# Transformer layer on eight cores: first h tiles out of PSUM, weights in halves, first scores behind two K and two Q units

## The chip, the cores and the metric

One Trainium2 chip, all 8 cores. Every core runs the same program on one element of the batch and exchanges nothing with the others. The metric is the device time of the slowest core, in microseconds (us), as the median of the runs. TensorE (PE) multiplies matrices, VectorE (DVE), ScalarE (ACT) and GpSimd (POOL) work element by element, SyncE (SP) issues DMAs. DMAs that also convert f32 to bf16 are issued from POOL here.

## What is computed

One layer with adaptive layer norm, per core on x of 2048 x 1024:

```python
mod = (_silu(L0_c) @ L0_wmod).reshape(L0_c.shape[0], 6, 1, -1)
sa, ca, ga, sb, cb, gb = (mod[:, 0], mod[:, 1], mod[:, 2], mod[:, 3], mod[:, 4], mod[:, 5])
...
h = _layernorm(x, axis=-1) * (1 + ca) + sa
x = x + ga * _L0_attn_ref(h, L0_attn_wq, ...)
h = _layernorm(x, axis=-1) * (1 + cb) + sb
x = x + gb * _L0_ffn_ref(h, L0_ffn_gate_w, ...)
```

The attention has Q, K and V projections of h, 16 heads of 64, softmax and an output projection. The heads are cut out by a plain reshape of the 2048 x 1024 result, so a head is a block of 128 tokens: all that one block of 128 tokens needs for attention is its own Q, K and V. It is followed by x + and a layer norm. The feed-forward part mixes 8 experts of 1024 x 1024 with gate weights. All weights come as f32 from HBM.

## The kernel before, in words

**Tiling.** Tokens are cut into 16 tiles of 128 (`NT`), one head block h each. Two tiles make a group g, which shares its Q, K, V units. Attention is 512 steps n (`NSTEP`), 32 for each h: in a step, ScalarE takes one exponential over 128 x 1024 scores. Two steps make a slot m; 8 steps make a chunk, whose result VectorE normalises in `take_chunk`. Behind attention come the experts (`JOBS`).

**Units.** Everything else that TensorE does during attention is cut into units: ("K", g, j) is a quarter of the K projection of group g (16 matmuls of 256 columns), Q the same, ("V", g, j) a quarter of V (8 matmuls of 512 columns), ("T", g, j) the transposes of an h tile into hT, ("M", g, j) the sum over partitions that finishes half a row of mod. `FIRST` is the list of units that run before attention's first slot, `units_of(h)` gives those mixed into block h. `pace()` lays out how many of their matmuls follow each slot (`QUOTA`) and in which slot a unit ends (`ENDS`); VectorE empties a unit's PSUM bank once its step is past that slot. `bank(u)`: the units of `FIRST`, but for the last, take turns in six banks of the scores' tiles; all others share one bank, `MISC`, and each waits for the one before it to be emptied (`unit_free`).

**A slot** (loop in `tensor`): wait for the exponential of step 2m + 1, write the scores of steps 2m + 3 and 2m + 4, multiply the probabilities of steps 2m and 2m + 1 by V, then issue the slot's share of units. Scores of the first two chunks' kinds need Q (Qn) and its swapped copy Qx, which VectorE makes after Q1 and after Q3; the second chunk (from step 16, issued in slot 6) waits for the second pair of copies (`qx_done`).

**The start.** SP loads two tiles of x, then 16 tiles of wmod, eight for ca and eight for sa. VectorE takes the statistics of x, then adds each wmod tile, scaled by one column of silu(c), to a sum (`accumulate`, `acc_step`). The M units make the sum over partitions on TensorE and broadcast it by a matmul with ones. VectorE copies 1 + ca and sa out of PSUM to CAb and SAb, and makes h = ((x - mean) * CAb) * rstd + SAb in two passes a tile (`centre`, `scale`). TensorE transposes h, VectorE copies it to hT, and K0 to K3, Q0, Q1 run. Then come the scores of steps 0 to 2, dummy matmuls, V0, and attention's loop. Dummy matmuls (`awake`, on a bank nobody reads) stand where TensorE would otherwise wait.

**The weights** are queued by POOL, in program order, after the eleventh sum (line 416): wk whole, half of wq (output columns 0 to 511, all that Q0 and Q1 need), the halves of wv, the second half of wq, then the next wmod tiles. K0 waits for wk, Q0 and Q2 for the halves of wq, V0 and V1 for the halves of wv. SP waits for the first half of wq (line 286) before it issues the loads of x for tiles 2 and 3, and for wv's second half before it loads bo, gamma, beta and the residual tiles. VectorE takes the statistics of tiles 2 and 3 at step 1 and makes their h at steps 5 and 9 (`ln1_tile`), two passes each.

**Lines** named in the rows: 349 loads x, 382 and 388 load weights, 543 M, 557 T, 575 Q and K, 586 V, 649 and 651 scores, 668 the product with V, 678 dummies; on VectorE 792 and 796 the sums, 852 the copy to hT, 858 Q and K out of PSUM, 866 and 867 the Qx copies, 896 the chunk, 908 and 913 centre and scale; 505 the exponential.

## Time and profile before

| | |
|---|---|
| median of 3 runs | 1085.68 us (1085.65 to 1086.0) |
| span of the profiled execution, slowest core | 1081.4 us; cores 1074.6 to 1081.4 |
| its own total | not listed; the median less this span is 4.3 us |
| TensorE busy | 1021.1 us, 94% |
| VectorE busy | 651.7 us, 60% |
| ScalarE busy | 519.0 us, 48% |
| POOL busy | 99.6 us, 9% |
| chain that ended last | PE 82%, DMA 7%, DVE 3% |
| DMA share in the first five slices of 27 us | 0.6 to 0.9, then mostly 0.5 and less |

How to read it: busy shares are means over stages. The chain of waits goes back from the last instruction to what released it, so the share it gives to DMA is time in which a transfer was what everything waited for. The granted clock of TensorE is 1.0 at 2.4 GHz and 0.5 at 1.2 GHz, and a mean between them says how much of a stretch ran at either. The idle time in brackets behind a row of a timeline is what the engine waited just before it, with what ended the wait. Line numbers are those of the kernel before.

### The profile page before, as it was taken

To read this page: it belongs to the slowest core of one execution; us is meant where nothing else is said; L and a number is where in the kernel's file an instruction comes from. 1 tells how busy PE (TensorE), PEld (TensorE's weight loads), DVE (VectorE), ACT (ScalarE), POOL (GpSimd) and SP (SyncE) were. 2 spreads that over 40 slices of the span, in tenths; PEclk is the share of its full clock that TensorE was granted. 3 is DMA by queue.
4 is the path that set the end of the run, shared out by engine and by line. 5 is a ranking of instruction groups with operands and counts; after the bars stand their busy time and mean duration, and the time that the engine had idled before them with its cause. 6 is when DMAs were issued, how large, how long until landed. Compare 5 with 4: busy or idle time off the path is not lost.

```text
span 1081.4 us, 22515 instructions; the slowest of 8 cores (1074.6 to 1081.4 us)
## 1 busy us (share of the span) xinstructions
PE 1021.1 (94%) x9060; PEld 514.6 (48%) x9060; DVE 651.7 (60%) x829; ACT 519.0 (48%) x625; POOL 99.6 (9%) x137
## 2 busy tenths in 40 slices
PE   0889998899999999999998999999999999999998
PEld 0355645445555465555554444444444444444443
DVE  4645677656666667656446458435653334847976
ACT  1037977889999999999997960000000000000000
POOL 1200112100011110000111121011010100000000
PEclk9899999999999999999999999999999999999999
DMA  8996945453242522413366546554032222010033
GB/s 240 215 188 214 176 119 157 128 108 83 87 108 80 119 68 63 113 36 64 61 124 106 100 92 108 165 78 78 1 42 38 36 43 77 2 65 15 1 156 155
DMA packets 83192, 105.63 MB, mean 98 GB/s; under 512 B 51953, under 2 KB 56049, under 8 KB 83090
## 3 DMA queue, kind: packets, MB, share of 16 engines
q0 software_dynamic: 22272, 42.03, 21.6%
q1 hardware_dynamic: 57698, 62.15, 20.2%
q8 instruction: 73, 1.20, 0.5%
q10 hardware_dynamic: 3120, 0.01, 0.2%
q14 instruction: 29, 0.24, 0.1%
HBM read 101.90 MB, written 16.78 MB: 110 GB/s over the span
## 4 chain that ended last, share of the span: by engine, by line
PE 82%; DMA 7%; DVE 3%; DVEq 3%; issue 2%; ACT 1%; POOL 1%; ACTq 0%; SPq 0%; POOLq 0%
PE P L730 39%; PE P L668 12%; PE P L649 10%; PE P L575 9%; DMA wq_sb<-wq 4%; PE P L607 4%; PE P L586 4%; DMA mod<-wmod 2%; PE P L618 2%; ACT PT L505 1%; DVEq L912 1%; DVEq L895 1%; DVE mod L796 1%; PE P L611 1%; PE P L543 0%
## 5 line engine op out<-in xcount | busy, mean ns | idle before, releaser
L505 ACT ACTIVATE PT<-P 128x1024 bf16<-128x1024 f32 x512 | 492.1, 1024 | 100.2 <-PE P L651 88.7
L1095 DVE SCALAR_TENSOR_TENSOR facc<-P,wgate,facc 128x1024 bf16<-128x1024 f32 x88 | 112.9, 1283 | 139.0 <-PE P L730 137.6
L668 PEld LDWEIGHTS P<-Vt,PT 128*128 128x128 bf16 x4096 | 139.8, 98 | 118.2 <-issue 117.9
L668 PE MATMUL P<-Vt,PT 128*128 128x65 bf16 x4096 | 170.3, 194 | 9.2 <-DVE ct L896 8.6
L730 PE MATMUL P<-wv_sb,h2T 128*128 128x512 bf16 x512 | 112.1, 379 | 0.0
L730 PE MATMUL P<-wk_sb,h2T 128*128 128x512 bf16 x512 | 111.3, 379 | 0.0
L730 PE MATMUL P<-wo_sb,h2T 128*128 128x512 bf16 x512 | 110.8, 379 | 0.0
L730 PE MATMUL P<-wq_sb,h2T 128*128 128x512 bf16 x432 | 94.2, 379 | 0.0
L649 PE MATMUL P<-Qn,Kt 64*128 64x512 bf16 x256 | 82.4, 383 | 3.5 <-DVE Qx L867 1.9
L649 PE MATMUL P<-Qx,Kt 64*128 64x512 bf16 x256 | 82.2, 381 | 0.7 <-ACT PT L505 0.6
L651 PE MATMUL P<-Qx,Kt 64*128 64x512 bf16 x256 | 82.5, 383 | 0.0
L651 PE MATMUL P<-Qn,Kt 64*128 64x512 bf16 x256 | 82.2, 381 | 0.0
L730 PEld LDWEIGHTS P<-wv_sb,h2T 128*128 128x128 bf16 x512 | 49.4, 98 | 61.9 <-issue 3.4
L730 PEld LDWEIGHTS P<-wo_sb,h2T 128*128 128x128 bf16 x512 | 50.1, 98 | 60.4
L730 PEld LDWEIGHTS P<-wk_sb,h2T 128*128 128x128 bf16 x512 | 49.9, 98 | 59.7
L575 PE MATMUL P<-hT,wq_sb 128*128 128x256 bf16 x512 | 67.4, 279 | 4.5 <-DVE Qn L858 3.3
L586 PE MATMUL P<-wv_sb,hT 128*128 128x512 bf16 x256 | 64.6, 378 | 2.3 <-ACT Vt L476 1.7
L730 PEld LDWEIGHTS P<-wq_sb,h2T 128*128 128x128 bf16 x432 | 42.0, 98 | 50.3
L575 PE MATMUL P<-hT,wk_sb 128*128 128x256 bf16 x512 | 64.2, 272 | 0.2
L403 POOL TENSOR_TENSOR xr<-xr,BETGA 128x1024 f32<-128x1024 f32 x16 | 35.8, 2237 | 303.0 <-ACT PT L505 261.8
L607 PE MATMUL P<-wo_sb,ctx 128*128 128x512 bf16 x240 | 61.4, 378 | 1.3 <-DVE u L804 0.7
L796 DVE SCALAR_TENSOR_TENSOR mod<-mod,s_col,mod 128x1024 f32<-128x1024 f32 x42 | 54.1, 1288 | 10.3 <-DMA mod<-wmod 7.4
(145 smaller groups left out, 918.8 us busy)
## 6 DMA issues: line engine op xcount, KB each, us to landing
mod<-wmod POOLq DMA_DIRECT2D x32, 512.0 KB, 4.8
xin<-x SPq DMA_DIRECT2D x16, 512.0 KB, 5.4
mod<-wmod SPq DMA_DIRECT2D x16, 512.0 KB, 9.9
xr<-x SPq DMA_DIRECT2D x16, 512.0 KB, 4.1
xnew<-xr SPq DMA_DIRECT2D x16, 512.0 KB, 2.6
wq_sb<-ew POOLq DMA_DIRECT2D x16, 256.0 KB, 6.1
wk_sb<-ew POOLq DMA_DIRECT2D x16, 256.0 KB, 5.9
wv_sb<-ew POOLq DMA_DIRECT2D x16, 256.0 KB, 6.7
```

The source lines that it names most:

```text
L403: q.tensor_tensor(xr[t % 2][:, :], xr[t % 2][:, :], BETGA[:, :], ALU.add).then_inc(sem["xrb_done"])
L505: q.activation(PT[n % 4][:, :], S[n % 3][:, :], AF.Exp, bias=-3.0, scale=0.125).then_inc(sem["exp_done"])
L575: mm = q.matmul(cols(out, i, 256), W[w][:, DM * fc + 128 * fo:DM * fc + 128 * (fo + 1)], cols(hT, fc, 256), start=(fc == 0), stop=(fc == N ...
L586: mm = q.matmul(out, hT4[:, fc, i, :], W[2][:, DM * fc + 512 * hh:DM * fc + 512 * (hh + 1)], start=(fc == 0), stop=(fc == NFC - 1))
L607: q.matmul(out, cols(ctx[g % 2], fc, 128), W[3][:, DM * fc + 512 * j:DM * fc + 512 * (j + 1)], start=(fc == 0), stop=False)
L618: mm = q.matmul(out, cols(h2T, NFC * g + fc, 128), W[0][:, DM * fc + 512 * j:DM * fc + 512 * (j + 1)], start=(fc == 0), stop=(fc == NFC - 1))
L649: q.matmul(cols(S[n % 3], 0, 512), Kt[0:64, kat:kat + 128], even[0:64, at:at + 512], start=True, stop=True)
L651: q.matmul(cols(S[n % 3], 1, 512), Kt[64:128, kat:kat + 128], odd[64:128, at:at + 512], start=True, stop=True).then_inc(sem["score"])
L668: mm = q.matmul(pv3[:, b, :], cols(PT[n % 4], 4 * i + b, 128), v4[:, h % 4, 2 * p + i, :], start=(p == 0 and i == 0 and b == 0), stop=(p = ...
L730: mm = q.matmul(cols(out, hh, 512), cols(h2T, NFC * t + fc, 128), W[e % 4][:, DM * fc + 512 * hh:DM * fc + 512 * (hh + 1)], start=(fc == 0 ...
L796: q.scalar_tensor_tensor(acc, stage, s_col[:, fc:fc + 1], acc, ALU.mult, ALU.add).then_inc(sem["acc_step"])
L1095: q.scalar_tensor_tensor(acc, ps[:, :], w, acc, ALU.mult, ALU.add).then_inc(sem["job_free"])
```

## The change

1. The first two h tiles. VectorE subtracts the mean of x and multiplies by rstd in place, in the middle of the sums (behind the fifth). When half a row of ca stands in PSUM, `mod_by_x` multiplies x by (1 + ca) straight from there: the first half between the 13th and 14th sums, the second behind the 16th. Then sa is added from PSUM into the h tile, in halves. ScalarE makes the copies CAb and SAb, which later tiles need (`mod_kept`), and copies the first h tile's transposes to hT; VectorE copies the second's.
2. wk is loaded in two halves with the first half of wq between them; K0 and K2 wait for their own half.
3. `FIRST` is now M, T, K0, K1, Q0, Q1, K2, K3, V0. The scores of steps 0 to 2 stand behind Q1. The first ten units use the ring of six banks (`RINGED`), K2, K3 and V0 the one bank MISC.
4. In head block 0, V3 stands ahead of Q2 instead of behind Q3. V1 takes one slot instead of two, and the last unit three instead of two.
5. Dummies: 8 ahead of T and 16 ahead of V0 are gone, 20 ahead of K0 are 12.

```diff
--- before.py
+++ after.py
@@ -33,7 +33,7 @@
 SEMAPHORES = (
     "c_in", "bqk_in", "bo_in", "gammabeta_in", "gbias_in", "bv_in", "gw_in", "eb_in",
     "wm_in0", "wm_in1", "wm_in2", "wm_in3", "wm_in4", "wm_in5", "gm_in0", "gm_in1", "gm_in2", "gbm_in0", "gbm_in1", "w_in0", "w_in1", "w_in2", "w_in3",
-    "wq_half", "wv_half",
+    "wk_half", "wq_half", "wv_half", "mod_kept",
     "x_in0", "x_in1", "xr_in0", "xr_in1", "xn_out0", "xn_out1",
     "ctx_in", "hT_in", "h2T_in", "xf_in0", "xf_in1", "xf_in2", "out",
     "const_done", "ident_done", "silu_done", "acc_step", "gamga_done",
@@ -57,7 +57,7 @@
     u = []
     g = h // 2 + 1
     if h == 0:
-        u += [("V", 0, 1), ("V", 0, 2), ("Q", 0, 2), ("Q", 0, 3), ("V", 0, 3)]
+        u += [("V", 0, 1), ("V", 0, 2), ("V", 0, 3), ("Q", 0, 2), ("Q", 0, 3)]
         u += [("T", 1, 0), ("T", 1, 1)] + [("Q", 1, j) for j in range(4)]
     elif h == 1:
         u += [("K", 1, j) for j in range(4)] + [("M", 2, 0), ("M", 2, 1)]
@@ -83,7 +83,8 @@
 
 
 FIRST = ([("M", 0, 0), ("M", 0, 1), ("M", 1, 0), ("M", 1, 1), ("T", 0, 0), ("T", 0, 1)]
-         + [("K", 0, j) for j in range(4)] + [("Q", 0, 0), ("Q", 0, 1), ("V", 0, 0)])
+         + [("K", 0, 0), ("K", 0, 1), ("Q", 0, 0), ("Q", 0, 1), ("K", 0, 2), ("K", 0, 3), ("V", 0, 0)])
+RINGED = 10
 ORDER = FIRST + [u for h in range(NT) for u in units_of(h)]
 UNIT = {u: k for k, u in enumerate(ORDER)}
 
@@ -99,7 +100,7 @@
     quota, ends = [0] * (NSTEP // 2), [-1] * len(FIRST)
     for h in range(NT):
         some = units_of(h)
-        wide = [SIZE[u[0]][1] for u in some] if h > 0 else [2] + 6 * [1] + 4 * [2]
+        wide = [SIZE[u[0]][1] for u in some] if h > 0 else 7 * [1] + [2, 2, 2, 3]
         for k in range(len(some)):
             if sum(wide) > BLOCKS and wide[k] == 2:
                 wide[k] = 1
@@ -268,7 +269,7 @@
     def bank(u):
 
         k = UNIT[u]
-        return cols(P[k % 6 // 2], k % 2, 512) if k < len(FIRST) - 1 else MISC
+        return cols(P[k % 6 // 2], k % 2, 512) if k < RINGED else MISC
 
     def gates(t, lo, n):
         return t[:, NEXP * lo:NEXP * (lo + n)].rearrange("p (t e) -> p t e", e=NEXP)
@@ -414,8 +415,9 @@
         q.memset(sel[:, :], 0.0)
         q.memset(v4[:, :, :, 64:65], 1.0).then_inc(sem["const_done"])
         q.wait_ge(sem["acc_step"], 11)
-        load_w(q, 1, wk_h)
+        load_half(q, 1, wk_h, 0, "wk_half")
         load_half(q, 0, wq_h, 0, "wq_half")
+        load_half(q, 1, wk_h, 1, "w_in1")
         load_half(q, 2, wv_h, 0, "wv_half")
         load_half(q, 2, wv_h, 1, "w_in2")
         load_half(q, 0, wq_h, 1, "w_in0")
@@ -496,6 +498,14 @@
         q.wait_ge(sem["const_done"], 1)
         q.wait_ge(sem["ln1_stat"], 1)
         rsqrt(q, 0, 2).then_inc(sem["ln1_rstd"])
+        for g, to, bias in ((0, CAb, 1.0), (1, SAb, 0.0)):
+            for j in range(2):
+                q.wait_ge(sem["unit_free"], UNIT[("M", g, j)] + 1)
+                q.activation(cols(to, j, 512), bank(("M", g, j)), AF.Identity, bias=bias
+                             ).then_inc(sem["mod_kept"])
+        q.wait_ge(sem["unit_done"], UNIT[("T", 0, 0)] + 1)
+        q.activation(hT4[:, :, 0, :], bank(("T", 0, 0)).bitcast(BF16).rearrange("p (f t) -> p f t", f=NFC),
+                     AF.Copy).then_inc(sem["unit_free"])
         for n in range(NSTEP):
             h, s = n // STEPS, n % STEPS
             if n % 2 == 0 and n >= 4:
@@ -534,7 +544,9 @@
         kind, g, j = u
         k = UNIT[u]
         out = bank(u)
-        if k >= len(FIRST):
+        if k == 6:
+            q.wait_ge(sem["mod_kept"], 4)
+        if k >= RINGED:
             q.wait_ge(sem["unit_free"], k)
         elif k >= 6:
             q.wait_ge(sem["unit_free"], k - 5)
@@ -565,8 +577,8 @@
                     q.wait_ge(sem["unit_free"], UNIT[("T", g, 1)] + 1)
                 else:
                     q.wait_ge(sem["hT_in"], 32 * (g - 1))
-            if g == 0 and kind == "K" and j == 0:
-                q.wait_ge(sem["w_in1"], 16)
+            if g == 0 and kind == "K" and j % 2 == 0:
+                q.wait_ge(sem[("wk_half", "w_in1")[j // 2]], 16)
             if g == 0 and kind == "Q" and j % 2 == 0:
                 q.wait_ge(sem[("wq_half", "w_in0")[j // 2]], 16)
             for i in range(2):
@@ -685,16 +697,14 @@
         awake(q, 20)
         for _ in units(q, FIRST[2:4]):
             pass
-        awake(q, 8)
         for _ in units(q, FIRST[4:6]):
             pass
-        awake(q, 20)
-        for _ in units(q, FIRST[6:-1]):
+        awake(q, 12)
+        for _ in units(q, FIRST[6:RINGED]):
             pass
         for n in range(3):
             scores(q, n)
-        awake(q, 16)
-        for _ in units(q, FIRST[-1:]):
+        for _ in units(q, FIRST[RINGED:]):
             pass
         for h in range(NT):
             filler = units(q, units_of(h))
@@ -981,6 +991,15 @@
         q.tensor_tensor(w3, w3, inv.unsqueeze(2).to_broadcast([128, n, NEXP]), ALU.mult
                         ).then_inc(sem["wpad_done"])
 
+    def mod_by_x(q, j):
+
+        q.wait_ge(sem["unit_done"], UNIT[("M", 0, j)] + 1)
+        q.drain()
+        for i in range(2):
+            last = q.scalar_tensor_tensor(cols(xin[i], j, 512), bank(("M", 0, j)), 1.0,
+                                          cols(xin[i], j, 512), ALU.add, ALU.mult)
+        last.then_inc(sem["unit_free"])
+
     def vector(q):
         q.wait_ge(sem["const_done"], 1)
         q.tensor_scalar(ident[:, :], identf[:, :], pidx[:, :], None, ALU.is_equal)
@@ -988,18 +1007,27 @@
         for i in range(2):
             ln1_stats(q, 0, i)
         q.wait_ge(sem["silu_done"], 1)
-        for k in range(16):
+        for k in range(13):
             accumulate(q, k)
-        evac(q, ("M", 0, 0))
-        evac(q, ("M", 0, 1))
-        centre(q, 0, xin[0][:, :], CAb[:, :])
-        centre(q, 1, xin[1][:, :], CAb[:, :], rbc)
-        evac(q, ("M", 1, 0))
-        evac(q, ("M", 1, 1))
-        q.wait_ge(sem["ln1_rstd"], 1)
-        scale(q, 0, hb[0][:, :], SAb[:, :]).then_inc(sem["hb_done"])
-        scale(q, 1, hb[1][:, :], SAb[:, :], rbc).then_inc(sem["hb_done"])
-        for u in FIRST[4:]:
+            if k == 4:
+                q.wait_ge(sem["ln1_rstd"], 1)
+                for i in range(2):
+                    q.tensor_scalar(xin[i][:, :], xin[i][:, :], mv[:, 2 * i:2 * i + 1],
+                                    rstd[:, i:i + 1], ALU.subtract, ALU.mult)
+        mod_by_x(q, 0)
+        for k in range(13, 16):
+            accumulate(q, k)
+        mod_by_x(q, 1)
+        for j in range(2):
+            q.wait_ge(sem["unit_done"], UNIT[("M", 1, j)] + 1)
+            q.drain()
+            for i in range(2):
+                last = q.tensor_tensor(cols(hb[i], j, 512), cols(xin[i], j, 512), bank(("M", 1, j)),
+                                       ALU.add)
+                if j == 1:
+                    last.then_inc(sem["hb_done"])
+            q.engine_nop().then_inc(sem["unit_free"])
+        for u in FIRST[5:]:
             evac(q, u)
         done = len(FIRST)
         k = 16
```

## Rows read from the trace of the kernel before

**Rows 1.** Cores: span from first to last instruction, mean granted TensorE clock.

```profile
core 0: 1081.4 us, clock 0.989
...
core 2: 1080.9 us, clock 0.988
...
core 6: 1081.4 us, clock 0.991
```

**Rows 2.** Chain that ended last, core 6: start us, us, what.

```profile
35.91 47.75 DMA wq_sb<-wq
```

**Rows 3.** Core 6, one window: length, busy us by engine, clock, DMA share, GB/s.

```profile
100.00:110.00 10.00, 10.00 (x142) 6.52 (x140) 5.70 (x9) 9.65 (x11) 0.53 (x1) 1.00 0.25 72
```

**Rows 4.** Timeline, TensorE, first matmuls of Q, group 1: cores 6, 0, 2.

```profile
97.14 1.03 PE L575 MATMUL P<-hT,wq_sb 128*128 128x256 bf16 x8
...
99.29 0.92 PE L575 MATMUL P<-hT,wq_sb 128*128 128x256 bf16 x7
...
96.24 1.03 PE L575 MATMUL P<-hT,wq_sb 128*128 128x256 bf16 x8
```

**Rows 5.** Timeline of VectorE, core 6: start, us, what, [idle before <- releaser].

```profile
27.54 0.75 DVE L792 TENSOR_SCALAR mod<-mod,s_col 128x1024 f32<-128x1024 f32 x1 [1.56 <-DMA mod<-wmod]
...
35.36 4.04 DVE L796 SCALAR_TENSOR_TENSOR mod<-mod,s_col,mod 128x1024 f32<-128x1024 f32 x3 [0.99 <-DMA mod<-wmod]
...
48.14 0.69 DVE L852 COPY hT<-P 128x1024 bf16<-128x1024 bf16 x1 [0.26 <-PE P L557]
```

**Rows 6.** DMA, then tiles: core 6's wk, wq, wv; core 0's wq.

```profile
wk_sb<-wk POOLq DMA_DIRECT2D x1, 2048.0 KB, 19.4
...
L388 POOL DMA_DIRECT2D wq_sb<-wq x2: 914/918/921, 33.3 to 35.9; - x2
...
DMA to landing us min/median/max: 25.2/36.5/47.7
...
L388 POOL DMA_DIRECT2D wv_sb<-wv x2: 903/908/913, 34.2 to 35.0; - x2
...
DMA to landing us min/median/max: 32.5/35.9/39.3
...
L388 POOL DMA_DIRECT2D wq_sb<-wq x2: 914/920/926, 34.1 to 36.7; - x2
...
DMA to landing us min/median/max: 25.0/36.7/48.3
```

**Rows 7.** Timeline of TensorE and VectorE, core 6, 64 to 97 us.

```profile
64.74 0.37 PE L649 MATMUL P<-Qn,Kt 64*128 64x512 bf16 x1 [1.91 <-DVE Qx L867]
...
65.50 5.31 PE L678 MATMUL P<-PT,ident 128*128 128x512 bf16 x16
...
74.47 1.02 PE L586 MATMUL P<-wv_sb,hT 128*128 128x512 bf16 x4 [0.34 <-DMA wv_sb<-wv]
...
83.79 1.91 PE L575 MATMUL P<-hT,wq_sb 128*128 128x256 bf16 x16 [0.70 <-DMA wq_sb<-wq]
...
86.67 1.91 PE L575 MATMUL P<-hT,wq_sb 128*128 128x256 bf16 x16
...
89.98 1.89 PE L586 MATMUL P<-wv_sb,hT 128*128 128x512 bf16 x8 [0.27 <-DVE Qn L858]
...
90.38 0.42 DVE L867 COPY Qx<-Qn 64x1024 bf16<-64x1024 bf16 x1
...
96.44 0.65 PE L668 MATMUL P<-Vt,PT 128*128 128x65 bf16 x16 [0.54 <-DVE ct L896]
```

**Rows 8.** Window 65 to 70 us, core 6, columns as in rows 3.

```profile
65.00:70.00 5.00, 5.00 (x20) 1.78 (x17) 0.00 (x0) 2.85 (x3) 0.00 (x0) 0.66 1.13 240
```

**Rows 9.** Timeline of TensorE: core 0's V2 and Q2, then core 2's Q2.

```profile
81.56 3.22 PE L586 MATMUL P<-wv_sb,hT 128*128 128x512 bf16 x8
...
85.93 1.91 PE L575 MATMUL P<-hT,wq_sb 128*128 128x256 bf16 x16
...
82.88 1.91 PE L575 MATMUL P<-hT,wq_sb 128*128 128x256 bf16 x16
```

## The prediction, written before the change was run

> **What bounds the kernel now.** Read the cores first: the slowest two stand at 1081.4 us and core 2 at 1080.9, with granted clocks of 0.988 to 0.991 [rows 1]. The time is that of the slowest core, so a gain must reach all three. Next comes the chain of waits on core 6: from 35.9 us it holds one piece of 47.75 us, the landing of wq's second half at 83.7 [rows 2]. Behind that lies dense attention: between 100 and 110 us TensorE is busy for all 10.00 us and ScalarE for 9.65 [rows 3]. Neither has much to give there, so an offset at the start should reach the end. The cores bear that out: the first matmul of Q of group 1 starts at 97.14 us on core 6, 99.29 on core 0 and 96.24 on core 2 [rows 4], and from there to the ends of [rows 1] it is 984.3, 982.1 and 984.7 us. The question is therefore how much earlier that point comes; nothing behind it is edited.
>
> The span of the profiled execution is 1081.4 us and the median of the runs 1085.68, so 4.3 us lie around the span (the execution's own total isn't listed). I change the span and add the 4.3.
>
> **The first h tiles.** Off VectorE's chain behind the last sum go two copies of 1 + ca, two of sa and four passes over 1024 columns, the centrings and scalings. Such a pass takes 1.35 us with its gap (three in 4.04 [rows 5]); I count 512 columns out of PSUM at half of it, 0.67. That makes 4 x 0.67 + 4 x 1.35 = 8.1 us. In come one pair of multiplies ahead of the last three sums, one pair behind them, and four adds, 512 columns each: 8 x 0.67 = 5.4. The two passes that centre and scale x have no row of their own. The nearest is the one-tensor product at 0.75 us [rows 5], the other end is the 1.35: 1.5 to 2.7 us for two, and I take 1.5, the same kind of instruction on the same shape. They stand among the sums, where VectorE waits for wmod, 1.56 us ahead of one sum [rows 5], so they cost nothing. Without that cover they would delay acc_step 11, which releases every weight load, by 1.5. The first pair of multiplies (1.3 us) meets a gap of 0.99 ahead of the last three sums [rows 5], so these end some 0.4 later. hT was complete at 48.83 [rows 5]; I expect 46.5 to 47.5, with ScalarE's copies of ca, of sa and of the first h tile counted in. They queue ahead of its first exponential, which isn't wanted before 58 us.
>
> **Weights in halves.** The queue that POOL feeds is full from 32 us on. wk whole took 19.4 us from its issue at 32.3, one issue of 1 us ahead of wq's first, so it landed at 51.7; the wq halves 25.2 and 47.7 after 33.3 and 35.9, so 58.5 and 83.7; the wv halves 32.5 and 39.3 after 34.2 and 35.0, so 66.7 and 74.3 [rows 6]. The new order is half of wk, half of wq, the rest of wk, wv, wv, wq. The bytes ahead of each of the last three are unchanged: SP's loads of x for tiles 2 and 3 follow wq's first half, so they start near 52 us instead of 58.5, but they stay ahead of wv in both. I estimate wk's first half at 45, wq's at 52, wk's second at 59 to 63 (58.5 and what x takes from it), then 66.7, 74.3 and 83.7 as before. The extra issue costs POOL 0.9 us [rows 6]; all are queued by 38 us, 7 us ahead of the first landing, and that hides it.
>
> Halves of wv land 7.6 us apart and wq's first half 6.8 behind wk [rows 6], 1024 KB each, one on the heels of the other. The Trainium skill, DMA: Bandwidth & Descriptors, section Anatomy of one DMA, gives each transfer on this path a fixed cost of about 2.0 us besides its bytes. Rival 4 says what that would do here if it were paid in series.
>
> **K, Q and the first scores.** K0, K1, Q0 and Q1 can run from about 49.5 us (hT, then 12 dummy matmuls): four units of 16 matmuls at some 1.8 (1.91 with the tail of one [rows 7]), 7.2 us. The scores follow 1.9 us behind [rows 7], near 58.6 against 64.74 before. K2 and K3 then wait for wk's second half, and each for the one PSUM bank to be emptied; V0 follows them. Before, V0 stood behind 16 dummies that ran from 65.50 to 70.8 [rows 7], though its weights had landed at 66.7. **None of this reaches the end**: V1 needs wv's second half from 74.3, and it started at 74.47, held by it [rows 7]. V0's slack is what lies between some 70 and 74. If wk's second half came so late that this slack were gone, every microsecond more would count.
>
> **The order in the first head block.** This is the edit that I count. V3 moves from behind Q3 to ahead of Q2, and V1 takes one slot instead of two. A slot with such a unit takes 2.88 us (83.79 to 86.67 [rows 7]). From V1 at 74.4, three slots give 83.0 for Q2. VectorE is later than that: V2's copy, two passes of 1.35 for tile 2, then V3's copy give 83.5. Both lie just under wq's landing at 83.7, so **Q2 stays at 83.8** and Q3 at 86.7. V3 at 89.98 goes [rows 7]. What is late next: the scores of the second chunk need Qx, whose last copy ends at 90.80 [rows 7]. V3, up to about 91.8, had covered it; now slot 6 begins near 90.95, **0.85 us sooner and not 2.9**. From there T and Q sit one slot earlier, and the wait of 0.54 us for the chunk's result [rows 7] can shrink or go: 0.85 to 1.4, and I take 1.2, since VectorE's sums still stand ahead of that chunk. Core 0: wq's last half lands at 36.7 + 48.3 = 85.0 [rows 6] but Q2 started at 85.93 [rows 9], so 0.8 more comes off there: 2.0. Core 2 had Q2 at 82.88 [rows 9]; three slots and VectorE's passes behind V1 give 83.4 there, 0.5 later, so 0.7 is left.
>
> **The clock.** V0 ends some 2 to 4 us ahead of V1's weights, and no dummies fill that now. Before, the scores waited 1.91 us for the Qx copy [rows 7]; behind that hole the mean granted clock from 65 to 70 us is 0.66 [rows 8], so part of it ran at 1.2 GHz, and the 16 dummies took 5.31 us [rows 7], where twice the eight of V3 (1.89 [rows 7]) make 3.6. One such stretch costs 1.7 us if it falls on the path. On core 0 one fell on V2, which took 3.22 us [rows 9]. The Trainium skill, TensorE: Matmul & The Clock Gate, section HAM oscillation, says that a wait on a transfer between groups of matmuls sends the engine back to half rate. By it V1 would run slow on every core; the rows on the scores agree for core 6. I allow for a stretch on the path in half of the cases; 0.3 to 0.7 of its 1.7 us is slack against wq's landing on cores 6 and 0, none on core 2.
>
> **Sum.** At the full clock cores 0, 6 and 2 end at 1081.4 - 2.0 = 1079.4, 1081.4 - 1.2 = 1080.2 and 1080.9 - 0.7 = 1080.2, 1.2 less than now. With one slow stretch on the path core 2 ends at 1081.9 and core 6 at 1081.6, 0.5 more. Between the two lies a span of 1080.9, so **1085.2 us**, 0.05% faster. A measurement of this kernel can tell no less than about 0.2% from no change, 2.2 us.
>
> **Rivals.** (1) *V3's slot comes off whole.* The Qx copies end sooner, with V3 no longer beside them, and slot 6 starts at the end of slot 5: 2.9 us gained where wq is waited for, 1082.8. For it: V3 waited 0.27 us for the Q copy [rows 7], so this chain is near. Against it: the Q copy and the two Qx copies follow Q3 in any order.
> (2) *The clock takes the place of the wait.* Slow stretches cover V1 and V2 on core 2: 2 x 1.7 less the 0.7, so 2.7 slower, 1088.4. It decides once the hole ahead of V1 is longer than the 1.91 us that ended the full clock before. Against it: if K2, K3 and V0 run slow themselves, they fill that hole.
> (3) *The change does not do what it says*: Q2 still waits for wq, and the slot of V3 is filled with T's and Q's waits on VectorE: 1085.7.
> (4) *The landings move.* One more half costs 2 us at wq's last landing: Q2 at 85.7, less the 1.2 gained, 1086.5. wk's second half beyond 66 us would push V0 and V1 by about as much.
>
> **How the numbers follow.** The forecast, with the clock either way, 0.50; rival 1 0.17; rival 2 0.13; rival 3 0.12; rival 4 0.08. Forecast, 3 and 4 lie within 0.2%: 0.70; faster 0.17, slower 0.13. The likeliest case alone spans 1084.4 to 1086.3. The range reaches down to rival 1's 1082.8, and up to 1088.2, just short of rival 2's value.
>
> **What would show it.** hT complete by 47.5; first scores near 58.6; the landings of wv and of wq's second half within 0.7 us of the old ones (else rival 4); V1 still started by wv's transfer; V1, V2, V3 and then Q2 at 83.8 on core 6, with a transfer or VectorE as what ended its wait (else rival 3); slot 6 held by the Qx copy (else rival 1); the granted clock from 74 us on (rival 2). The prediction is wrong if wk's second half lands beyond 66, if Q2 starts before 82 or after 85.5, or if the rest behind Q of group 1 leaves 982 to 985 us.

## The result: 0.33% faster, where 0.05% was forecast

| | kernel before | changed kernel |
|---|---|---|
| median of 20 runs each, side by side on one chip | 1086.18 us | 1083.62 us |
| ratio, with its interval | 1 | 0.9967 [0.9952, 0.9982] |
| profiled execution: time | not listed; estimate 1083 | 1083.71 us |
| profiled execution: span of the slowest core | 1081.4 us [rows 1] | 1082.2 us |
| cores in that execution | 1074.6 to 1081.4 us | 1078.1 to 1082.2 us |

The ratio, and all spans worked out from runs below, leave out the executions in which the cores of one die ran at a lower granted clock and took some per cent longer; the two medians count all 20 runs, so they don't divide into the ratio.

Read together, the last three rows are the first lesson. By its profile the changed kernel is 0.8 us *longer*; by its runs it is some 3 us shorter. The time of the changed kernel's profiled execution is known, and it lies 1.5 us above its slowest span; the same difference, 1.5 to 1.7 us, stands in every run of every kernel below. So the profile of before, with its span of 1081.4, must have shown an execution of about 1083 us (an estimate: 1081.4 + 1.5 or so), and not one of 1085.7. Of the 4.3 us that the prediction put around the span, some 1.5 lay around it, and by the other 2.8 that execution was a quick one.

The page of the changed kernel, its busy times:

```profile
PE 1016.5 (94%) x9028; PEld 512.4 (47%) x9028; DVE 650.2 (60%) x830; ACT 522.1 (48%) x630; POOL 100.3 (9%) x138
```

Its cores:

```profile
core 2: 1079.6 us, clock 0.990
core 3: 1082.2 us, clock 0.987
...
core 6: 1079.9 us, clock 0.988
```

The timeline of VectorE on core 6 answers to [rows 5] (start, us, what, then the idle time ahead of it and what ended it):

```profile
34.85 1.29 DVE L999 SCALAR_TENSOR_TENSOR xin<-P,xin 128x512 f32<-128x512 f32 x2
36.24 4.05 DVE L806 SCALAR_TENSOR_TENSOR mod<-mod,s_col,mod 128x1024 f32<-128x1024 f32 x3
...
46.41 0.69 DVE L862 COPY hT<-P 128x1024 bf16<-128x1024 bf16 x1 [0.86 <-PE P L569]
```

The first pair of multiplies stands ahead of the last three sums and ends them at 40.29 instead of 39.40; hT is complete at 47.10 instead of 48.83. The timeline of TensorE on the same core answers to [rows 7]:

```profile
57.79 0.37 PE L661 MATMUL P<-Qn,Kt 64*128 64x512 bf16 x1 [1.91 <-DVE Qx L877]
...
66.54 1.67 PE L598 MATMUL P<-wv_sb,hT 128*128 128x512 bf16 x7 [3.22 <-DMA wv_sb<-wv]
...
73.11 3.57 PE L598 MATMUL P<-wv_sb,hT 128*128 128x512 bf16 x8 [3.31 <-DMA wv_sb<-wv]
...
78.49 1.67 PE L598 MATMUL P<-wv_sb,hT 128*128 128x512 bf16 x7
...
81.13 1.89 PE L598 MATMUL P<-wv_sb,hT 128*128 128x512 bf16 x8
...
84.58 1.91 PE L587 MATMUL P<-hT,wq_sb 128*128 128x256 bf16 x16 [0.42 <-DVE Vt L880]
...
87.46 1.91 PE L587 MATMUL P<-hT,wq_sb 128*128 128x256 bf16 x16
...
90.88 0.61 PE L569 MATMUL P<-ident,hb 128*128 128x128 bf16 x8 [0.38 <-DVE Qn L868]
```

The first scores start at 57.79 instead of 64.74. V0 and V1 both wait for their weights, 3.22 and 3.31 us, and the second hole costs the clock: V1 takes 3.57 us where V3 takes 1.89, and the window around it (columns as in [rows 3]) shows it at 0.62 of full speed, a mixture of the 2.4 and the 1.2 GHz level.

```profile
70.00:75.00 5.00, 1.89 (x5) 0.73 (x6) 1.79 (x5) 1.41 (x3) 0.00 (x0) 0.62 1.16 164
```

Q2 is no longer held by wq's transfer but by VectorE's copy of V3, and starts at 84.58 where it stood at 83.79. What follows it is denser. From Q2 to the first K of group 1 it is 29.25 us (84.58 to 113.83) on core 6 now, and 31.16 (83.79 to 114.95) before. First the changed kernel:

```profile
94.32 1.03 PE L587 MATMUL P<-hT,wq_sb 128*128 128x256 bf16 x8
...
96.57 1.04 PE L587 MATMUL P<-hT,wq_sb 128*128 128x256 bf16 x8
...
106.62 0.71 PE L587 MATMUL P<-hT,wq_sb 128*128 128x256 bf16 x5
...
113.83 1.91 PE L587 MATMUL P<-hT,wk_sb 128*128 128x256 bf16 x16
```

Then the kernel before, with two more rows of its core 6. TensorE also waited for an exponential of ScalarE there, behind the second half of V1, and the scores at 91.80 open its slot 6:

```profile
79.03 0.37 PE L649 MATMUL P<-Qn,Kt 64*128 64x512 bf16 x1 [1.54 <-ACT PT L505]
...
91.80 0.39 PE L649 MATMUL P<-Qx,Kt 64*128 64x512 bf16 x1
...
114.95 1.91 PE L575 MATMUL P<-hT,wk_sb 128*128 128x256 bf16 x16
```

Core 6 came out close to what was written for it, K of group 1 1.12 us earlier (1.2 forecast) and the end 1.5, but partly by luck. Its wv landed at 73.0 instead of 74.3 and its wq at 81.5 instead of 83.7 in this execution, so V1 started 1.36 us earlier, and the slow V1 took 1.68 us of that back. Over the eight cores K of group 1 stands at 114.8 us on average in this profile and at 114.0 in that of before. One execution each does not show the gain; the runs do.

### The profile page after: what moved, and what is told of

Same layout as the page of the kernel before. It is cut to its first block, busy times and chain, and to the rows that moved or that the text cites. A ratio compares the mean times of both kernels' runs of the same rounds, so it can differ in the third digit from the quotient of the medians.

```text
span 1082.2 us, 22466 instructions; the slowest of 8 cores (1078.1 to 1082.2 us)
## 1 busy us (share of the span) xinstructions
PE 1016.5 (94%) x9028; PEld 512.4 (47%) x9028; DVE 650.2 (60%) x830; ACT 522.1 (48%) x630; POOL 100.3 (9%) x138
## 4 chain that ended last, share of the span: by engine, by line
PE 85%; DMA 6%; DVE 3%; DVEq 3%; issue 1%; ACT 1%; POOL 1%; ACTq 0%; SPq 0%; POOLq 0%
PE P L740 39%; PE P L680 12%; PE P L661 11%; PE P L587 9%; PE P L598 5%; PE P L619 5%; DMA wv_sb<-wv 4%; DMA mod<-wmod 2%; PE P L630 2%; ACT PT L515 1%; DVE mod L806 1%; DVEq L922 1%; PE P L623 1%; DVEq L905 1%; PE P L555 0%
## 5 line engine op out<-in xcount | busy, mean ns | idle before, releaser
L663 PE MATMUL P<-Qx,Kt 64*128 64x512 bf16 x256 | 82.9, 385 | 0.0
L740 PEld LDWEIGHTS P<-wo_sb,h2T 128*128 128x128 bf16 x512 | 50.1, 98 | 60.4
L587 PE MATMUL P<-hT,wq_sb 128*128 128x256 bf16 x512 | 66.8, 277 | 4.3 <-DVE Qn L868 3.3
L806 DVE SCALAR_TENSOR_TENSOR mod<-mod,s_col,mod 128x1024 f32<-128x1024 f32 x42 | 54.1, 1288 | 10.8 <-DMA mod<-wmod 7.1
```

Of the source, the lines that this page charges most:

```text
L587: mm = q.matmul(cols(out, i, 256), W[w][:, DM * fc + 128 * fo:DM * fc + 128 * (fo + 1)], cols(hT, fc, 256), start=(fc == 0), stop=(fc == N ...
L663: q.matmul(cols(S[n % 3], 1, 512), Kt[64:128, kat:kat + 128], odd[64:128, at:at + 512], start=True, stop=True).then_inc(sem["score"])
L740: mm = q.matmul(cols(out, hh, 512), cols(h2T, NFC * t + fc, 128), W[e % 4][:, DM * fc + 512 * hh:DM * fc + 512 * (hh + 1)], start=(fc == 0 ...
L806: q.scalar_tensor_tensor(acc, stage, s_col[:, fc:fc + 1], acc, ALU.mult, ALU.add).then_inc(sem["acc_step"])
```

## The experiments

Ratios are to the kernel before on the same chip. Beside them stand two numbers worked out from the spans that each kernel's runs list: the mean over all cores and runs, and the median of the slowest core, in us. The last column has the same two for the kernel before on that chip. For the result itself they are 1079.4 and 1081.5 in the changed kernel; the spans of before beside it are not on record. "Wait at Q2" is the idle time ahead of Q2's first matmul that a transfer ended, by the timelines of the eight cores.

### What the kernel before does in other executions, and the order alone

The first is the kernel before itself, once more:

> The kernel before, unchanged, for the spans of all its executions core by core. The after result lists 1.5 us between the slowest core's span and the time; the forecast took 4.3 us, so the profiled execution of before (span 1081.4) would be one of its quick ones. If that is so, the slowest core's span is 1084 to 1085 in the median here, the time 1.5 us above it, ratio 1.000. If the 4.3 us belong to this kernel, spans are near 1081.5 and the times 4 us above.

The second takes the new order of units and nothing else:

```diff
-        u += [("V", 0, 1), ("V", 0, 2), ("Q", 0, 2), ("Q", 0, 3), ("V", 0, 3)]
+        u += [("V", 0, 1), ("V", 0, 2), ("V", 0, 3), ("Q", 0, 2), ("Q", 0, 3)]
-        wide = [SIZE[u[0]][1] for u in some] if h > 0 else [2] + 6 * [1] + 4 * [2]
+        wide = [SIZE[u[0]][1] for u in some] if h > 0 else 7 * [1] + [2, 2, 2, 3]
```

> The kernel before with only the new order of block 0 (V3 ahead of Q2, V1 in one slot, the last unit in three). If the order makes the whole gain, as the forecast had it: ratio 0.9965 to 0.998 and slot 9 some 1 to 2 us earlier for the same landings. If the gain lies in the dummies and the earlier V0, the ratio is 0.999 to 1.0005.

| | ratio | mean core | slowest core | before beside it |
|---|---|---|---|---|
| before, again | 0.9998 [0.9985, 1.0011] | 1081.1 | 1084.3 | 1081.0, 1084.6 |
| order alone | 0.9985 [0.9972, 0.9999] | 1079.4 | 1083.4 | 1081.0, 1084.6 |

The repeat came out as expected for a quick first execution. The order alone gains 0.15%; its ratio stands between the two ranges written beforehand. Now to the trace of the repeat; its core 7, timeline of TensorE:

```profile
79.13 1.89 PE L586 MATMUL P<-wv_sb,hT 128*128 128x512 bf16 x8
...
85.94 3.51 PE L575 MATMUL P<-hT,wq_sb 128*128 128x256 bf16 x16 [3.79 <-DMA wq_sb<-wq]
...
90.43 1.91 PE L575 MATMUL P<-hT,wq_sb 128*128 128x256 bf16 x16
...
93.74 1.89 PE L586 MATMUL P<-wv_sb,hT 128*128 128x512 bf16 x8 [0.27 <-DVE Qn L858]
...
100.91 1.03 PE L575 MATMUL P<-hT,wq_sb 128*128 128x256 bf16 x8
...
118.71 1.47 PE L575 MATMUL P<-hT,wk_sb 128*128 128x256 bf16 x12
```

and its windows:

```profile
80.00:85.00 5.00, 2.16 (x25) 0.95 (x23) 2.27 (x4) 2.63 (x3) 0.00 (x0) 1.00 0.69 145
85.00:90.00 5.00, 4.06 (x22) 2.38 (x23) 0.43 (x1) 0.12 (x1) 0.00 (x0) 0.66 0.83 287
```

wq's second half lands later there than in [rows 6]; TensorE stands for 3.79 us, and behind the hole Q2 runs at the low level, so that Q3 starts 4.49 us after Q2 and not 2.88. On this core one late landing costs the wait and then 1.6 us more. Over the eight cores:

| | wait at Q2, mean (range) | cores with a slow Q2 | Q2 to K of group 1 |
|---|---|---|---|
| before, the profile of the prediction | 0.6 (0 to 1.95) | 0 of 8 | 31.2 |
| before, again | 1.8 (0.2 to 3.8) | 4 of 8 | 31.2 to 32.8 |
| order alone | 0.2 (0 to 1.4) | 0 of 8 | 29.2 |

In the repeat the cores with waits of 1.81, 2.31, 2.71 and 3.79 us went slow, and one with 1.99 did not. With V3 in front of Q2 only one core still waits for wq, 1.4 us.

The hole is not the whole difference between the two executions of the kernel before. The cores' mean span is 2.7 us longer in the repeat, but K of group 1 comes only 1.25 us later there; the other 1.5 lie behind it. Nor was the slowest core the one with the late landing: core 7 above ended at 1083.0, and core 0, with the wait of 1.99 and no slow Q2, at 1084.0.

On core 7 of the order alone:

```profile
75.10 3.51 PE L586 MATMUL P<-wv_sb,hT 128*128 128x512 bf16 x8 [2.22 <-DMA wv_sb<-wv]
...
82.44 1.89 PE L586 MATMUL P<-wv_sb,hT 128*128 128x512 bf16 x8
...
85.86 1.91 PE L575 MATMUL P<-hT,wq_sb 128*128 128x256 bf16 x16 [0.40 <-DVE Vt L870]
...
88.74 1.91 PE L575 MATMUL P<-hT,wq_sb 128*128 128x256 bf16 x16
...
97.86 1.04 PE L575 MATMUL P<-hT,wq_sb 128*128 128x256 bf16 x8
...
107.91 0.71 PE L575 MATMUL P<-hT,wq_sb 128*128 128x256 bf16 x5
109.59 0.71 PE L575 MATMUL P<-hT,wq_sb 128*128 128x256 bf16 x5
...
115.08 1.91 PE L575 MATMUL P<-hT,wk_sb 128*128 128x256 bf16 x16
```

Two cores with Q2 at the same place, 85.94 and 85.86, reach K at 118.71 and 115.08: 3.63 us apart. 1.6 of them are the clock of Q2. Of the other 2.0, 1.4 lie ahead of slot 8, in which the first matmuls of Q of group 1 stand before and the second eight of them now (100.91 less the 1.6, against 97.86), and 0.6 behind it: slots with eight matmuls of Q are 2.01 us apart, those with five 1.68 (107.91 to 109.59), since the last unit now has three slots. Together it is about V3's own busy time, 1.89 us, which now lies ahead of Q2.

### The other edits without the order, and the dummies alone

The changed kernel with the old order and slots:

> The changed kernel with the old order of block 0 put back. If the order makes the gain: 0.9995 to 1.001 against before. If the rest of the change makes it: 0.996 to 0.998.

And the kernel before without its 16 dummies ahead of V0 (`awake(q, 16)` deleted, nothing else):

> The kernel before without the 16 dummies ahead of V0 and nothing else. If V0 behind its dummies holds V1 in the slower executions (their cost at the half clock is 1.7 to 3.4 us), ratio 0.997 to 0.9985. If V1 waits for its weights whatever V0 does, 1.000; if the missing dummies let the clock fall ahead of V1, 1.001 to 1.003.

| | ratio | mean core | slowest core | before beside it |
|---|---|---|---|---|
| all but the order | 0.9986 [0.9975, 0.9997] | 1081.0 | 1083.3 | 1081.0, 1084.6 |
| no dummies | 0.9991 [0.9975, 1.0008] | 1079.9 | 1082.9 | 1081.0, 1084.6 |

All but the order is worth about as much as the order, 0.14 and 0.15%, and the two make the whole 0.33% within their intervals. This ratio too stands between the ranges written beforehand. The prediction had put nothing on them but a cost. The two act differently: the order takes 1.7 us off the mean core and 1.2 off the slowest, the rest 0.1 and 1.3. The timelines show a reason for the rest, though only a partial one: V1 ran slow there (72.79, then 76.34 for its second half, on core 0), so V2 comes later, the wait at Q2 is 0.4 us on average (0 to 1.6), and no core had a slow Q2. The slow stretch is paid at V1, where part of it overlaps the wait for wq.

Deleting the 16 dummies alone can't be told from no change. In its profile core 7 waited 2.74 us for wq, ran Q2 slow and ended at 1088.8, the slowest; core 3 waited 2.31 us and did not run slow. The dummies did not hold V1: with them or without, V1 starts 0.1 to 0.2 us behind wv's landing on nearly every core.

### Is it the wait for wq? The landing itself made earlier

One wait of SP, ahead of its loads of bo, the gate bias, gamma, beta and the two tiles xr, waits for wq's second half instead of wv's, in the kernel before. They move the same bytes a few microseconds later; nothing else changes:

```diff
-        q.wait_ge(sem["w_in2"], 16)
+        q.wait_ge(sem["w_in0"], 16)
```

> The kernel before, only that SP waits for wq's second half, not for wv's, before it issues bo, gamma, beta and the residual tiles: nothing shares the queue with wq's last half. In the repeat of before Q2 waited up to 3.8 us for that half and then ran at the half clock on the late cores. Theory 'the hole ahead of Q2' (V3 fills it, so the order gains): wq lands 1 to 3 us earlier, mean span of the cores 1 to 2 us lower, ratio 0.9975 to 0.9985. Theory 'one slot less between Q3 and the second chunk' (the forecast's 0.85 us, whatever wq does): 0.9995 to 1.0005.

0.9977 [0.9964, 0.9989], mean 1079.0, slowest 1081.8. wq's second half lands at 80.3 on average instead of 82.4 to 83.2, no core waits for it at Q2, and none runs slow there. Core 7:

```profile
80.90 1.89 PE L586 MATMUL P<-wv_sb,hT 128*128 128x512 bf16 x8
...
83.87 1.91 PE L575 MATMUL P<-hT,wq_sb 128*128 128x256 bf16 x16
...
86.74 1.91 PE L575 MATMUL P<-hT,wq_sb 128*128 128x256 bf16 x16
```

With the old order of units and the old everything else, this edit to one wait takes 1.7 us off the mean core and 2.5 off the slowest (the kernel before beside it: 1080.7 and 1084.3), as was written for the hole ahead of Q2. That shows that the late landing of wq costs the old order about this much.

### Is it only the clock? The same hole, filled with dummies

The kernel before, with ten dummy matmuls ahead of Q2's wait:

```diff
+            if g == 0 and kind == "Q" and j == 2:
+                for _ in range(10):
+                    q.matmul(out, ident[:, :], hT[:, 0:512], start=True, stop=True)
```

> The kernel before with 10 dummies (2.2 us) ahead of Q2; landings unchanged. It keeps the clock through the wait for wq and takes nothing off the wait. If the half clock behind the hole makes the late cores late (Q2 and Q3 some 4.4 us apart instead of 2.9): slowest core 1 to 1.5 us lower, mean unchanged or 0.5 higher, ratio 0.9985 to 0.9995. If it is the wait alone: slowest unchanged, mean up to 1 us higher, ratio 1.000 to 1.001.

1.0004 [0.9988, 1.0019], mean 1081.9, slowest 1084.7 (the kernel before beside it: 1080.6 and 1084.4). Q2 to Q3 is 2.88 us on all eight cores, but the dummies' tail stands in front of the landed weights: Q2 starts at 85.9 on average, 1.8 us behind the landing at 84.1. On core 7:

```profile
86.96 2.32 PE L572 MATMUL P<-hT,ident 128*128 128x512 bf16 x10
...
89.11 1.91 PE L578 MATMUL P<-hT,wq_sb 128*128 128x256 bf16 x16
```

What the clock gives back the dummies take. By what was written beforehand this is the outcome of "the wait alone", so the clock's own share of the loss is read from the timelines above and not shown by this run. V3 in the hole has to be run anyway; dummies are added to it.

### The hole ahead of V1, and the early landing in the new kernels

The changed kernel opens a new hole ahead of V1. Eight dummies ahead of it, behind V0 and its slots:

```diff
         for _ in units(q, FIRST[RINGED:]):
             pass
+        awake(q, 8)
```

> The changed kernel with 8 dummy matmuls (1.7 us) between V0 and the first slot, in the hole ahead of V1. If the half clock on V1 and V2 costs what it shows (V1 3.6 us instead of 1.9 on core 3) and V1 to Q2 is the path now: mean span 0.7 to 1.5 us lower, ratio 0.9985 to 0.9993 of the changed kernel, 0.9955 to 0.996 of before. If Q2 still waits for wq instead: no change, 0.9967.

0.9966 [0.9952, 0.9979], mean 1078.6, slowest 1081.4. Six runs stand behind it. Q2 comes at 84.2 on average instead of 85.1 to 85.5, and the mean core gains 0.8, but the slowest (1081.5 to 1081.7 without) doesn't and the ratio is that of the changed kernel. So the prediction's slow stretch is there and costs the mean core about 0.8 us; in the time of the slowest core no cost can be told.

The edit to SP's wait was then added to the order alone, to the changed kernel with these dummies, and to the changed kernel itself:

> The kernel before with SP's loads behind wq's second half and the new order of block 0. If the order gained by filling the hole ahead of Q2, little is left for it once wq lands early: mean 1078.5 to 1079, 0 to 0.5 below SP's change alone. If it gains a slot by itself (the forecast's 0.85 to 1.2 us): mean 1077.8 to 1078.2.

> The changed kernel with both additions: 8 dummies behind V0 and SP's loads behind wq's second half. If the half clock on V1 and, on a few cores, wq's landing are what is left of the start: mean 1078 to 1078.5, slowest 1080.5, 0.001 below the changed kernel. If the slots from V1 to Q2 (three at 2.9 us) are the path whatever the landing: as with the dummies alone, mean 1078.6, slowest 1081.4.

> The changed kernel with SP's loads behind wq's second half. wq lands near 80.3 instead of 82.7. If Q2 is held by the slots from V1 and the V3 copy (a wait of 0.42 us for that copy ended its idle time on most cores), nothing changes: mean 1079.4, slowest 1081.6, 0.997. If late wq landings still set the slowest core: 1080.5 to 1081.

| | ratio | mean core | slowest core | before beside it |
|---|---|---|---|---|
| order, SP later | 0.9966 [0.9950, 0.9982] | 1078.3 | 1081.1 | 1080.6, 1084.4 |
| changed, SP later, 8 dummies | 0.9966 [0.9953, 0.9979] | 1078.3 | 1081.4 | 1080.6, 1084.4 |
| changed, SP later | 0.9976 [0.9963, 0.9989] | 1080.0 | 1082.5 | 1081.4, 1085.4 |
| changed, once more | 0.9973 [0.9960, 0.9986] | 1079.4 | 1081.7 | 1080.6, 1084.4 |

The last row is the changed kernel again, on the same chip as the first two:

> The changed kernel again, on one chip with the next three. Mean span of the cores 1079.4 and slowest core 1081.5 in the median, as in the first result; ratio 0.9965 to 0.9975. If the narrow spread of that result was the chip's, the slowest comes out at 1083 here.

In the kernel with the old order the earlier landing was worth 0.23%; in the changed kernel no gain can be told (0.9976 against 0.9967 and 0.9973). There Q2 waits for V3's copy and not for wq, and starts 2.7 us behind wq's landing on average. That is the other half of the proof: the landing has left the path. With the eight dummies as well the slowest core stands at 1081.4, as was written for the case that the slots from V1 to Q2 are the path.

The row "order, SP later" says something more. No core waits for wq in it, and none did in SP's change alone, yet the new order still brings K of group 1 from 114.2 to 112.3 us on average, while Q2 stays where it was (83.0 and 83.1). By the runs it brings the mean core from 1.7 to 2.3 us below the kernel before, between the two cases written beforehand. So V3 fills another wait as well. Core 6 of SP's change alone, then core 7 with the order:

```profile
72.07 1.02 PE L586 MATMUL P<-wv_sb,hT 128*128 128x512 bf16 x4
...
76.87 0.37 PE L649 MATMUL P<-Qn,Kt 64*128 64x512 bf16 x1 [1.78 <-ACT PT L505]
...
80.86 1.91 PE L575 MATMUL P<-hT,wq_sb 128*128 128x256 bf16 x16
```

```profile
74.71 1.89 PE L586 MATMUL P<-wv_sb,hT 128*128 128x512 bf16 x8 [1.23 <-DMA wv_sb<-wv]
...
80.43 1.89 PE L586 MATMUL P<-wv_sb,hT 128*128 128x512 bf16 x8
...
83.85 1.91 PE L575 MATMUL P<-hT,wq_sb 128*128 128x256 bf16 x16 [0.40 <-DVE Vt L870]
```

V1 in two slots leaves TensorE waiting for ScalarE's exponential, 1.1 us on average in the profile of before, 0.7 in its repeat and 1.0 with SP's change. With V1 in one slot this wait is gone on every core of every profile, and on the two cores shown V1 to Q2 takes 9.14 us with V3 inside and 8.79 without. It is also gone, or nearly (0.0 and 0.1 us), in the two kernels that keep the old order and have no dummies ahead of V0. No run has the new order of units with the old width of V1, so how much belongs to either is open.

### Which of the other edits carries its part

The changed kernel with wk loaded whole, everything else kept:

```diff
-        load_half(q, 1, wk_h, 0, "wk_half")
+        load_w(q, 1, wk_h)
         load_half(q, 0, wq_h, 0, "wq_half")
-        load_half(q, 1, wk_h, 1, "w_in1")
-            if g == 0 and kind == "K" and j % 2 == 0:
-                q.wait_ge(sem[("wk_half", "w_in1")[j // 2]], 16)
+            if g == 0 and kind == "K" and j == 0:
+                q.wait_ge(sem["w_in1"], 16)
```

> The changed kernel with wk loaded whole again, ahead of wq's first half. K0 then starts at 51 to 52 and Q0 near 57.5, K3 ends near 67, V0 still ahead of 71, a shorter hole in front of V1. Forecast's theory, no effect on the end through landings: 0.9965 to 0.997. If the halves narrow the cores' spread: slowest core 1 us later, 0.9975 to 0.998.

0.9986 [0.9977, 0.9996], mean 1080.0, slowest 1083.0. Its interval overlaps that of the changed kernel. wq's second half lands at 81.9 on average, 0.7 to 1.0 us earlier than in the changed kernel, and wq's first half at 57.2 instead of 51.2, while K2 and K3 stand behind Q0 and Q1. On core 5 that reaches V1:

```profile
58.91 6.39 PE L586 MATMUL P<-hT,wq_sb 128*128 128x256 bf16 x32 [3.18 <-DMA wq_sb<-wq]
...
67.97 3.57 PE L586 MATMUL P<-hT,wk_sb 128*128 128x256 bf16 x16
...
75.44 1.89 PE L597 MATMUL P<-wv_sb,hT 128*128 128x512 bf16 x8 [1.05 <-DVE Kt L867]
...
78.76 1.89 PE L597 MATMUL P<-wv_sb,hT 128*128 128x512 bf16 x8
```

V0 starts at 75.44 and V1 at 78.76 with no transfer in front of it. That is one core. On average K of group 1 comes at 112.7 us there, 1.6 to 2.1 us earlier than in the changed kernel, and yet the runs are not faster, so why whole wk might lose is not shown. That the new order of K and Q needs the halves is likely from core 5; the halves without that order were not run.

The changed kernel with the h tiles made the old way (copies of 1 + ca and sa, centring and scaling behind the sums):

> The changed kernel with the first h tiles made the old way (copies of 1 + ca and sa, centre, scale, both hT copies on VectorE). Forecast's theory, nothing of the first h tiles reaches the end: 0.9967 as the changed kernel, hT 1 to 2 us later. If the earlier hT does carry part of the gain: 0.998 to 0.999.

0.9995 [0.9971, 1.0020], mean 1080.5, slowest 1083.0. The interval reaches from next to the changed kernel's 0.9967 to a loss of 0.2%: the result is inconclusive.

The dummies were taken up again: put back into the changed kernel (16 of them behind the first scores), and taken out of the order alone, without and with SP's later wait:

> The changed kernel with the 16 dummies put back, behind the first scores and ahead of K2. They end near 63 to 66 at the half clock, K2, K3 and V0 follow, V0 ends near 73. If the dummies are what costs (they spend the slack ahead of V1 and leave the hole ahead of Q2): slowest core 1 us or more later, 1082.7 and over. If they only fill a wait for wk's second half: as the changed kernel, 1081.6, or 0.5 less for a warmer V1.

> The kernel before with the new order of block 0 and without the 16 dummies ahead of V0; h tiles, wk and the order of K and Q as before. If order and dummies are the whole gain: mean 1079.4 or less, slowest 1081.6, 0.997. If the halves of wk and the early K and Q narrow the spread (wk whole in the changed kernel gave 1083.0): slowest 1082.7 to 1083.3, 0.998.

> SP's loads later, the new order, no 16 dummies, all else as before. V1 meets a hole of 3 us and runs at the half clock. If V1 to Q2 is the path once wq lands early: 0.5 to 1 us later in the mean than with the dummies (1078.3), slowest 1082. If the dummies cost by themselves: mean 1077.5 to 1078.

| | ratio | mean core | slowest core | before beside it |
|---|---|---|---|---|
| changed, 16 dummies back | 0.9966 [0.9943, 0.9989] | 1079.8 | 1082.6 | 1081.4, 1085.4 |
| order, no dummies | 0.9971 [0.9956, 0.9986] | 1079.2 | 1082.2 | 1081.4, 1085.4 |
| order, SP later, no dummies | 0.9963 [0.9949, 0.9978] | 1078.8 | 1081.0 | 1081.4, 1085.4 |

The new order and the deleted line give as much as the whole change within the intervals, with the old h tiles, wk in one piece and the old order of K and Q. The early h tiles, the halves and the early scores, most of the diff, have no gain of their own that these runs can tell. Whether the deleted dummies carry the second 0.14% is not settled: taking them out of the order alone goes from 0.9985 to 0.9971, putting them back into the changed kernel does nothing, and all these intervals overlap. None of the versions above is measurably faster than the changed kernel.

## Why the prediction was wrong

**The step that failed** is the "Sum", in two of its terms. The first is the one that it put at nothing: all but the order was to reach the end only as a cost, the slow stretch ahead of Q2, and that brought the 1.2 us of the order down to 0.5. Measured, all but the order is worth 0.14% (1.5 us) and not less than nothing. Which edit carries it is not shown; the new order with the dummies deleted reaches 0.9971 without the other edits.

The second term is the order's own, in "The order in the first head block", where the gain was worked out for "Core 0", core 2 and core 6 from where Q2 stood in one execution. That V3 fills a wait for wq is right. Its size was read from waits of 0 to 1.95 us, 0.6 on average, with no slow Q2 behind them; the repeat has 1.8 on average, up to 3.8, and on half of its cores a Q3 that is 1.4 to 1.6 us later still. Making wq land earlier in the kernel before took away 1.7 us of the mean core and 2.5 of the slowest. The order alone takes 1.7 and 1.2, where 1.2 was forecast for the slowest. The sum also left out the wait for ScalarE's exponential behind V1, 0.7 to 1.1 us on average, which the same edit removes. That the profiled execution had been a quick one was to be seen in the prediction's own first sum, where it put 4.3 us "around the span".

The time is that of the slowest core, and there the changed kernel, once more, gains 2.7 us where the mean over the cores gains 1.2. The cores lie closer together: their spans have a standard deviation of 1.6 us in the changed kernel and 2.4 to 2.8 before. This is not the work of V3 in front of Q2, for with the order alone it is 2.6; with all but the order it is 1.9, with the order and no dummies 1.9. What narrows it is not shown.

**The h tiles**: 46.5 to 47.5 forecast, 47.10 measured, the sums ending 0.9 us later and not 0.4. That none of it reaches the end agrees with the run without it that gave 0.9971, but the run made to test it was inconclusive. **The landings**, as means over all cores: wk's first half 44.9 (forecast 45), wq's first 51.2 (52), wk's second 60.4 (59 to 63). For the others single executions differ by up to 1.9 us, so all profiles are taken together, with wk whole and with wk in halves. wv's first half lands at 66.8 and 67.7, its second at 73.7 and 74.4, and wq's second half, where SP's wait was as before, at 82.9 and 82.5. So wv's first landing moved by more than the 0.7 us allowed, its second by about as much, and wq's was not later. **Rival 4 fell**: 2 us at the last landing were not there. The Trainium skill, DMA: Bandwidth & Descriptors, section Anatomy of one DMA, has about 2.0 us fixed for each transfer. Here the transfers were queued together, and one more of them did not move the last landing by that.

**K, Q and the first scores**: near 58.6 forecast, 57.79 measured on core 6 and up to 61.12 on core 2, with the same 1.91 us hole ahead. V1 still waits for wv, so V0's earlier place is not on the path.

**The order**: slot 6 was to begin 0.85 us sooner behind Q2, held by the Qx copy. On core 6 it begins at 91.42, 6.84 us behind Q2, where it was 8.01 (83.79 to 91.80), so 1.2 sooner:

```profile
91.42 0.39 PE L661 MATMUL P<-Qx,Kt 64*128 64x512 bf16 x1
```

It follows T without a wait, and T had waited for the copy of Q3 (0.38 us at 90.88). "0.85 us sooner and not 2.9" was right only as far as the next slots: 1.4 us between Q2 and slot 8 (range 0.85 to 1.4). The sentence "nothing behind it is edited" was wrong. The list of slot widths in the same diff gives the last Q unit three slots, and 0.6 us more come off behind slot 8, so Q2 to K takes 29.2 to 29.3 us on every core of the order alone and of the changed kernel, and 31.2 before. **Rival 1** has the time nearest to the 1083.6 measured, 1082.8, but by luck: its mechanism fell. The Qx copies did not end sooner; the last one ends 7.01 us behind Q2's start on core 6 in both kernels. **Rival 3 fell**: Q2's wait was not handed on.

**Q2 "stays at 83.8"** missed by 0.8 on core 6 (84.58), and Q2 left the band of 82 to 85.5 on four cores, 87.75 on core 3. By the prediction's own sign it is wrong in this. Q2 is now held by V3's copy, and that is the clock step: V1 slow behind its hole, allowed for in half of the cases and present on seven of the eight cores. V1 to Q2 takes 10.8 us on average in the changed kernel and 9.2 with the eight dummies and the early landing, so the price of 1.7 for a stretch was right. On core 3, the slowest, V1 started last and Q2 followed it by 11.95 us:

```profile
75.80 3.57 PE L598 MATMUL P<-wv_sb,hT 128*128 128x512 bf16 x8 [2.99 <-DMA wv_sb<-wv]
...
87.75 1.91 PE L587 MATMUL P<-hT,wq_sb 128*128 128x256 bf16 x16 [0.42 <-DVE Vt L880]
```

The rest behind the first Q of group 1 was not to leave 982 to 985 us. It is 983.6 to 985.6 on the eight cores, just outside on core 6, where that Q now stands one slot earlier.

On core 6 V1 took 3.57 us behind a wait of 3.31 us for its weights. The Trainium skill, TensorE: Matmul & The Clock Gate, section HAM oscillation, says that a wait on a transfer between groups of matmuls sends the engine back to half rate; the rows at V1 agree. But in the repeat of the kernel before Q2 took 3.51 us behind a wait of 3.79, and the prediction had no such stretch at Q2 in its sum, since its profile had none. **Rival 2** had the mechanism but not its weight: the change takes a slow stretch away from Q2 and puts one on V1, and the sum of both is not the 2.7 us of loss that it named.

**What stays open**: what carries the second 0.14% (the deleted dummies, and with them the wait for the exponential, are candidates); how the order's gain divides between V3 in the wait for wq and V1 in one slot; and what varies behind K of group 1. That "an offset at the start should reach the end" holds only roughly: from the first K of group 1 to the end it is 964.7 us on average in the profile of before and 966.2 in its repeat, and up to 968.5 on single cores. On core 0 of the repeat the waits for a copy of the chunk's result (`ct`) between 205 and 250 us sum up to 3.5 us, on core 1 to 1.9. No experiment was made on that.

## What to carry to other kernels

When a transfer ends a wait on the path, read that wait on every core and in a second execution before pricing it: a profile whose span lies well below the median of the runs may have hidden part of it. Fill such a hole with work that has to be done anyway; in the one case tried here, dummies ahead of the wait gave back the clock and took it again as delay. An edit that is expected to reach the end only as a cost should still be run alone. And when units change places in a hand-written schedule, follow the slot widths to the end of the block: here 0.6 of the 2.0 us came from slots that the moved unit had left, and a wait for another engine went with the width of a slot.

## What the runs showed of the hardware

- Loads issued from SP delay weights that POOL's queue is bringing in: held back until wq has landed, they let its second half land at 80.3 instead of 82.4 to 83.2 us, and in the changed kernel at 81.2 instead of 82.6 to 82.9.
- The low clock level behind a hole isn't strictly a matter of its length: at Q2 waits of 1.81, 2.31, 2.71 and 3.79 us cost it in the repeat of the kernel before, and one of 1.99 did not; without the 16 dummies one of 2.74 cost it and one of 2.31 did not.
- The landing of one and the same half (wq's second) varies from 81.0 to 85.8 us among the cores of one execution, the repeat of the kernel before.
